# Sixteen like steps a turn in a stage of attention and scans, with outputs summed over pairs of heads

## The diff under test

A step always has one piece of a projection (three matmuls), which runs five pieces ahead of the scores, and one scan with its decay and its product with C. The outputs are spread too: each step does the three matmuls of one head and one row tile. Two heads are summed in the bank, in two steps that follow each other, and VectorE then adds the bank to the residual; so a turn has eight such sums and additions in place of four. The first piece of a turn's outputs is done in the last step of its own turn. The residual has two buffers, one sequence each, and the output weights are loaded in two halves, each when its pair of heads is done. The diff, cut (the semaphore counts of the loads and of `o_high` change likewise):

```diff
     SCALE = float(HD) ** -0.5
     HP, HB, ADD_LAG = 2, 8, 4
     T_LAG, V_LAG = 5, 6
-    OUT0 = V_LAG
-    PROJECT = {0: [(1, 0)], 1: [(1, 1)], 2: [(1, 2), (1, 3)], 5: [(2, 0), (2, 1)], 6: [(2, 2), (2, 3)],
-               10: [(3, k) for k in range(KT)], 12: [(4, 0)], 13: [(4, 1)], 14: [(4, 2), (4, 3)]}
+    Q_LEAD = ST + 1
     Q_OUT = {3: 1, 7: 2, 11: 3, 15: 4}
-    SCANS = [0, 0, 1, 1, 0, 1, 2, 2, 2, 2, 2, 1, 1, 1, 0, 0]
-    FIRST_SCAN = [sum(SCANS[:i]) for i in range(STEPS + 1)]
+    PAIRS, PH = 2, GH // 2
+    GROUPS = PAIRS * ST
+    OUT0 = STEPS - 1
     with ExitStack() as ctx:
         sb = lambda n, s, d=F32: ctx.enter_context(nc.sbuf_tensor(n, s, d))
         ps = lambda n: ctx.enter_context(nc.psum_tensor(n, [P, T], F32))
...
         o_s = sb("o_s", [P, GH, 2, T], F32R)
-        xa = sb("xa", [P, ST, T])
+        xa = sb("xa", [P, 2, ST, T])
...
-            def load_wo(it):
-                h0 = it % TPB * GH
-                sp.dma_start(wo_s[:].bitcast(F32), scr.wo[h0:h0 + GH].rearrange("h p two f -> p h two f"))\
-                    .then_inc(wo_in, 16)
+            def load_wo(it, pair):
+                h0, h = it % TPB * GH + pair * PH, slice(pair * PH, pair * PH + PH)
+                sp.dma_start(wo_s[:, h].bitcast(F32), scr.wo[h0:h0 + PH].rearrange("h p two f -> p h two f"))\
+                    .then_inc(wo_in[pair], 16)
+
+            def load_xa(b):
+                sp.dma_start(xa[:, b % 2], x[b].rearrange("(s p) f -> p s f", p=P)).then_inc(x_in, 16)
+
+            def store_x1(b):
+                sp.dma_start(scr.x1[b], xa[:, b % 2]).then_inc(x1_st, 16)
 
             def load_bc(n):
...
                                 sp.wait_ge(xk_in, 16 * (b + 1))
                             load_xk(b + 1)
                     if j == 2 and it:
-                        sp.wait_ge(out_ps, it * ST + 4)
-                        load_wo(it)
-                    if j == 3 and new and b:
-                        sp.wait_ge(acc, it * ST + 1)
-                        sp.dma_start(scr.x1[b - 1], xa[:]).then_inc(x1_st, 16)
-                        sp.wait_ge(x1_st, 16 * b)
-                        sp.dma_start(xa[:], x[b].rearrange("(s p) f -> p s f", p=P)).then_inc(x_in, 16)
+                        sp.wait_ge(out_ps, it * GROUPS + ST)
+                        load_wo(it, 0)
+                    if j == 2 and it % TPB == 1 and b + 1 < B:
+                        if b:
+                            sp.wait_ge(x1_st, 16 * b)
+                        sp.wait_ge(x_in, 16 * (b + 1))
+                        load_xa(b + 1)
+                    if j == 3 and it:
+                        sp.wait_ge(out_ps, it * GROUPS + GROUPS)
+                        load_wo(it, 1)
+                    if j == 0 and it % TPB == 1 and b:
+                        sp.wait_ge(acc, (it - 1) * GROUPS + 1)
+                        store_x1(b - 1)
             for k in range(KT):
                 sp.wait_ge(m_add, TURNS * PIECES - KT + k + 1 + HB)
...
@@ -751,15 +763,21 @@
                 pe.matmul(ops[:], v_s[:, t * P:t * P + P], pt_s[:, t % 2], start=t == 0, stop=t == ST - 1)\
                     .then_inc(pv, 1)
 
-            def output(u, s):
-
-                if s == 0:
-                    pe.wait_ge(o_lo, u.g4 + 1)
-                    pe.wait_ge(wo_in, u.it * 16)
-                pe.wait_ge(acc, u.g4 + (s - ST + 1))
+            def output(u, i):
+
+                n = (i - OUT0) % STEPS
+                back = 0 if i == OUT0 else GROUPS
+                pair, s, h = n // (2 * ST), n // 2 % ST, n // (2 * ST) * PH + n % 2
+                if n % (2 * ST) == 0:
+                    pe.wait_ge(o_lo, u.g4 + (1 + PH if pair == 0 else 1))
+                    pe.wait_ge(wo_in[pair], u.it * 16 + (16 if pair == 0 else 0))
+                if n % 2 == 0:
+                    pe.wait_ge(acc, u.g8 + (pair * ST + s - back + 1))
                 c = slice(s * P, s * P + P)
-                split_matmuls(pe, ups[:], [(o_s[:, h, HI, c], o_s[:, h, LO, c]) for h in range(GH)],
-                              [(wo_s[:, h, HI], wo_s[:, h, LO]) for h in range(GH)]).then_inc(out_ps, 1)
+                last = split_matmul(pe, ups[:], o_s[:, h, HI, c], o_s[:, h, LO, c], wo_s[:, h, HI], wo_s[:, h, LO],
+                                    n % 2 == 0, n % 2 == 1)
+                if n % 2 == 1:
+                    last.then_inc(out_ps, 1)
 
             def body(u):
                 if u.first:
@@ -767,6 +785,7 @@
                         pe.wait_ge(xt_in[k], 16)
                         project(u, 0, 0, k)
                     pe.wait_ge(xk_in, 16)
+                    project(u, 0, 1, 0)
                 if not u.tail:
                     slot = u.it // TPB % 2
                     slot = slot if u.first or u.final else pe.snap(slot)
@@ -777,15 +796,15 @@
                         scores(u, slot, i)
                     if u.has(i - T_LAG):
                         transpose(u, i - T_LAG)
-                    for j, k in PROJECT.get(i, ()):
-                        if u.has(j * ST) and not u.tail:
-                            if j == GH and k == 0:
-                                pe.wait_ge(xk_in, (u.it + 1) // TPB * 16 + 16)
-                            project(u, after if j == GH else slot, j, k)
+                    j, k = divmod(i + Q_LEAD, KT)
+                    if u.has(j * ST) and not u.tail:
+                        if j == GH and k == 0:
+                            pe.wait_ge(xk_in, (u.it + 1) // TPB * 16 + 16)
+                        project(u, after if j >= GH else slot, j, k)
                     if u.has(i - V_LAG):
                         values(u, i - V_LAG)
-                    if not u.first and OUT0 <= i < OUT0 + ST:
-                        output(u, i - OUT0)
+                    if (i == OUT0 and not u.tail) or (i != OUT0 and not u.first):
+                        output(u, i)
 
             turns(pe, body)
 
...
                         o_high(u, (i - V_LAG - ST) // ST)
                     if not u.tail:
-                        for k in range(FIRST_SCAN[i], FIRST_SCAN[i + 1]):
-                            decay(u, k)
+                        decay(u, i)
                         exps(u, i)
                         if u.has(i - 1):
                             normalise(u, i - 1)
...
-            def add_out(u, s):
-                if s == 0:
+            def add_out(u, i):
+                n = i // 2 - GROUPS
+                if i == 1:
                     dve.wait_ge(x_in, (u.it - 1) // TPB * 16 + 16)
-                dve.wait_ge(out_ps, u.g4 + (s + 1))
-                dve.wait_ge(acc, u.g4 + (s - ST + 1))
-                dve.tensor_tensor(xa[:, s], ups[:], xa[:, s], ALU.add).then_inc(acc, 1)
+                dve.wait_ge(out_ps, u.g8 + (n + 1 + GROUPS))
+                dve.wait_ge(acc, u.g8 + (n + 1))
+                slot = (u.it - 1) // TPB % 2
+                xs = xa[:, slot if u.tail else dve.snap(slot), i // 2 % ST]
+                dve.tensor_tensor(xs, ups[:], xs, ALU.add).then_inc(acc, 1)
 
             def scan(u, k):
                 dve.wait_ge(m_da, u.g16 + (k + 1))
@@ -910,12 +931,11 @@
                     if not u.tail:
                         if u.has(i - 1):
                             row_scale(u, i - 1)
-                        for k in range(FIRST_SCAN[i], FIRST_SCAN[i + 1]):
-                            scan(u, k)
-                            if u.has(k - 1):
-                                times_c(u, k - 1)
-                    if not u.first and OUT0 <= i < OUT0 + ST:
-                        add_out(u, i - OUT0)
```

More of the change, by code:

```diff
@@ L580, in attention_and_scan @@
         hps = [ps(f"hps{k}") for k in range(HP)]
[L581 to L584, removed]
+        names = ("xk_in x_in x1_st q_ps q_hi q_lo s_ps smax p_exp rc p_nrm t_ps pt_sb pv o_hi o_lo out_ps acc "
+                 "m_da m_dbu m_scan m_prod m_add").split()
+        (xk_in, x_in, x1_st, q_ps, q_hi, q_lo, s_ps, smax, p_exp, rc, p_nrm, t_ps, pt_sb, pv, o_hi, o_lo,
+         out_ps, acc, m_da, m_dbu, m_scan, m_prod, m_add) = [
             ctx.enter_context(nc.semaphore("a_" + n)) for n in names]
@@ L588, in attention_and_scan @@
         dt_in, y_in, y_st = several("dt_in", KT), several("y_in", KT), several("y_st", KT)
-        xt_in = several("xt_in", KT)
+        xt_in, wo_in = several("xt_in", KT), several("wo_in", PAIRS)
         block = ctx.enter_context(nc.Block())
@@ L639, in _ @@
             load_wq(GH)
-            load_wo(0)
-            sp.dma_start(xa[:], x[0].rearrange("(s p) f -> p s f", p=P)).then_inc(x_in, 16)
+            for pair in range(PAIRS):
+                load_wo(0, pair)
+            load_xa(0)
             for it in range(TURNS):
@@ L683, in _ @@
                 store_y(B - 1, k)
-            sp.wait_ge(acc, TURNS * ST + 1)
-            sp.dma_start(scr.x1[B - 1], xa[:]).then_inc(x1_st, 16)
+            sp.wait_ge(acc, TURNS * GROUPS + 1)
+            store_x1(B - 1)
             sp.wait_ge(x1_st, 16 * B)
```

(27 more changed lines are left out.)

## What the kernel has to compute

```python
def attention(Q_input, Wq, Wk, Wv, Wo):            # H, HD = 16, 128
    Q = (Q_input @ Wq).reshape(b, s, H, HD)
    K, V = Q_input @ Wk, Q_input @ Wv
    scores = jnp.einsum('bshd,btd->bhst', Q, K) * SCALE
    attn = jax.nn.softmax(scores, axis=-1)
    head_out = jnp.einsum('bhst,btd->bshd', attn, V)
    return head_out.reshape(b, s, H * HD) @ Wo

def step(state, inp):                              # 16 states, 512 channels, 512 positions
    d, b, c, u = inp
    state = state * jnp.exp(d[..., None] * A) + (d * u)[..., None] * b[:, None, :]
    return state, jnp.einsum('bdn,bn->bd', state, c)

x = x + attention(layernorm(x), Wq, Wk, Wv, Wo)
x = x + scan_block(ctx, layernorm(x), ...)
x = x + mixture_of_experts(layernorm(x), ...)
```

## The kernel as it stood

| | before |
| --- | --- |
| time, median of 3 (lowest to highest) | 2430.35 us (2429.75 to 2431.34) |
| the profiled execution: its own time, and its span | 2429.99 us, 2428.3 us |
| busy share of the span, TensorE matmuls / VectorE / ScalarE / GpSimd | 86% / 63% / 52% / 48% |
| mean granted clock of TensorE | 0.948 of full speed |

### One profiled run, no edit

The page is one execution under the profiler, slowest core; times in us unless marked ns, Lnnn a source line. Parts: engine busy times, 40 slices in busy tenths (PEclk is TensorE's granted clock), DMA queues, the critical chain, the costliest instruction groups (busy, mean ns, idle before and its releaser), DMA issues. The chain is left out here.

```text
span 2428.3 us, 31509 instructions
## 1 busy us (share of the span) xinstructions
PE 2088.2 (86%) x9028; PEld 1540.8 (63%) x9028; DVE 1517.7 (63%) x2606; ACT 1257.5 (52%) x2368; POOL 1154.6 (48%) x893
## 2 busy tenths in 40 slices
PE   5654488888888888888887599989999999999998
PEld 3322255555655566655654477768888887888886
DVE  5886577777777777767774655325555555555554
ACT  3444377676666666666674433224444444444442
POOL 1643466656665666656663033324444443444441
PEclk8766699999999999999999799999999999999999
DMA  8763722245223532243222522112332222332223
GB/s 270 249 222 149 288 109 93 104 160 193 91 104 126 189 136 82 84 169 131 102 78 78 192 88 87 53 65 85 93 95 88 87 86 78 94 88 86 86 86 147
DMA packets 135608, 296.99 MB, mean 122 GB/s; under 512 B 12096, under 2 KB 67392, under 8 KB 131088
## 3 DMA queue, kind: packets, MB, share of 16 engines
q1 hardware_dynamic: 135568, 296.52, 35.7%
HBM read 234.09 MB, written 62.39 MB: 122 GB/s over the span
## 5 line engine op out<-in xcount | busy, mean ns | idle before, releaser
L1610 POOL TENSOR_TENSOR rc<-rt,cwb 128x512 f32<-128x512 f32 x256 | 332.6, 1299 | 467.2 <-ACT rt L1588 464.4
L934 POOL TENSOR_TENSOR hb<-mam_s,bcs 128x512 f32<-128x512 f32 x256 | 329.2, 1286 | 255.4 <-DMA bcs<-s_bc 181.7
L942 POOL TENSOR_TENSOR mam_s<-mam_s,hb 128x512 f32<-128x512 f32 x256 | 328.5, 1283 | 154.4 <-DVE hb L895 114.1
L890 DVE TENSOR_TENSOR_SCAN hps<-hps,hb 128x512 f32<-128x512 f32 x256 | 312.6, 1221 | 76.4 <-ACT hps L832 73.1
L1623 DVE TENSOR_TENSOR hf<-rc,rt 128x512 f32<-128x512 f32 x256 | 179.0, 699 | 264.9 <-POOL rc L1610 264.9
L1588 ACT ACTIVATE rt<-z 128x512 f32<-128x512 f32 x256 | 152.7, 596 | 298.2 <-PE z L37 251.2
L832 ACT ACTIVATE hps<-mam_s,a_neg 128x512 f32<-128x512 f32 x256 | 178.1, 696 | 220.3 <-DVE hb L895 218.3
L869 DVE TENSOR_REDUCE nmax<-sps 128x1 f32<-128x512 f32 x256 | 175.4, 685 | 157.3 <-PE sps L37 157.3
L751 PE MATMUL ops<-pt_s,v_s 128*128 128x512 f32 x512 | 264.7, 599 | 9.7 <-DMA v_s<-s_v 8.1
L741 PE MATMUL tps<-ident,p_s 128*128 128x128 f32 x1024 | 162.7, 282 | 127.8 <-ACT pt_s L818 125.6
L741 PEld LDWEIGHTS tps<-ident,p_s 128*128 128x128 f32 x1024 | 114.0, 141 | 212.9 <-ACT pt_s L818 164.3
(11 more groups left out here) (244 smaller groups left out, 4493.7 us busy)
## 6 DMA issues: line engine op xcount, KB each, us to landing
wq_s<-s_wq SPq DMA_DIRECT2D x64, 512.0 KB, 4.7
bcs<-s_bc SPq DMA_DIRECT2D x64, 512.0 KB, 3.9
wo_s<-s_wo SPq DMA_DIRECT2D x16, 2048.0 KB, 8.6
w_nat<-in_L_ffn_w SPq DMA_DIRECT2D x128, 256.0 KB, 4.6
cwb<-s_cw SPq DMA_DIRECT2D x64, 512.0 KB, 4.5
s_wo<-wo_sp SPq DMA_DIRECT2D x4, 2048.0 KB, 7.3
s_xk<-xk SPq DMA_DIRECT2D x4, 2048.0 KB, 7.6
s_mam<-mam SPq DMA_DIRECT2D x16, 512.0 KB, 3.3
```

What stands on the lines that cost most here:

```text
L890: dve.tensor_tensor_scan(hps[k % HP][:], hps[k % HP][:], hb[:, k % HB], 0.0, ALU.mult, ALU.add)\
L934: pool.tensor_tensor(hb[:, k % HB], mam_s[:, DTU, k % KT], bcs[:, n % 2, 0], ALU.mult).then_inc(m_dbu, 1)
L942: pool.tensor_tensor(y, y, hb[:, k % HB], ALU.add).then_inc(m_add, 1)
L1610: pool.tensor_tensor(rc[:, n % 2], rt[:, n % 2], cwb[:, q, c * T:c * T + T], ALU.mult).then_inc(c_ok, 1)
```

## On the chip

Change in run time: +2.2%.

The kernel with the change takes 2483.19 us (median of 4, 2479.7 to 2486.51) against 2430.58 us before: 1.0216 of the time before, 95% interval 1.0199 to 1.0234. It is 53 us slower, clear of no change; whether by more than 2% the interval leaves open.

What follows compares the result with a forecast made beforehand. With no engine full and TensorE's work unchanged, all gain had to come from its 8 us idle a turn; 4.4 us back a turn, 70 us in all, gave 2430 - 70 = 2360 us, range 2315 to 2425.

Steps and rivals of the forecast that it cites:

- the waits that TensorE had, some 8 us a turn: Attention and scan stage: TensorE idles 12 to 13% of a turn, about 8 us; 4.4 us a turn was expected back.
- the new outputs at nothing in its sum: Output additions: four more of 678 ns a turn on VectorE, 0.17 us a step, with no time added to the forecast.
- VectorE's load of some 3.1 us a step: Attention and scan steps: VectorE's mean 2.96 us plus 0.17 us for the added additions, staying below TensorE.
- The other side: Single output bank: each of 128 additions holds TensorE 0.8 us, only 70 us won, about 2460 us; slower had chance 0.15.
- Transposes waiting for ScalarE: Attention steps: transposes wait for ScalarE to empty their bank, 7.6 us a turn, most of TensorE's idle time.
- What the prediction held back for: Four steps a turn: VectorE splits queries before its row maximum, waiting for ScalarE 19.6 us in 24 waits, delaying later transposes.
- TensorE's busy share, 3.55 us a step: Attention and scan stage: TensorE's mean load with like steps, 0.875 x 4.06 us; none of its work is removed.

## Afterwards

### Why the prediction was wrong

**The main cause.** The change is slower because TensorE waits 154.0 us for its one output bank, the tile in which it sums the outputs: on average 1.2 us for each of 128 additions. The bank's sum is complete at the end of a step, but in VectorE's order the addition that frees it stands at the end of the next step, behind that step's row maximum, scan and product with C. With the addition moved ahead of the scan, and nothing else changed, the kernel took 2323.6 us in place of 2483.2, and the wait was 19.7 us. With it moved ahead of the product only, the kernel took 2417.5 us and the wait was 87.4 us.

**Which step failed.** The prediction was 2360 us, in a range of 2315 to 2425. It took the waits that TensorE had, some 8 us a turn, won back a bit over half of them, 70 us, and put the new outputs at nothing in its sum, because VectorE's load of some 3.1 us a step stays under TensorE's. In place of nothing they made TensorE wait 154.0 us for the bank. A load says how much work an engine has in a step; it doesn't say when in the step an instruction comes. In the trace of the kernel after, VectorE was idle when the sum in the bank was complete (0.91 us, waiting for the next scores) and started the addition 3.1 us later, by its order. The counterexample is in the kernel with the early addition: the same 128 additions of 0.68 us cost TensorE 19.7 us.

**The other side was named, at the right place.** The prediction's strongest case against itself was this bank, at 0.8 us an addition and 2460 us. It measured 1.2 us and 2483 us; the prediction saw the risk but gave being slower a chance of 0.15. It said that the addition has one step's time, and didn't work out where in that step it stands. A pair of steps (counted from 0) begins with an odd one, and the addition of a pair stands at the end of the next odd step, in which TensorE already wants the bank for the next pair. In the trace of the kernel after TensorE is ready for the bank 2.7 us after the sum is complete, and VectorE is through with the addition 3.8 us after it: first the next scores, then a row maximum, a scan and a product of 0.69, 1.21 and 0.67 us, then the addition. In the kernel before, an addition stood in the step that made the sum, and TensorE needed the bank a step later; its wait was 2.4 us in all.

**The gain was real.** Transposes waiting for ScalarE were to shrink with like steps. They did: 125.6 us before, 27.8 us with like projections and scans alone, 3.0 us with the whole change. The forecast was 70 us. Like projections and scans alone gave 56 us; with the rest of the change too and the early addition it was 107 us, more than forecast. So the rest of the change, the spread outputs with their loads and buffers, was worth 51 us (2374.8 to 2323.6) with the addition early, and cost 108 us (2374.8 to 2483.2) with it late. One instruction's place decides 160 us. What the prediction held back for was there too: where VectorE also splits queries, every fourth step, the kernel with the early addition usually took 3.89 us in place of 3.38 us; but head outputs are split there as well, and the two were not tried apart.

**TensorE's load was read a little high.** The prediction took TensorE's busy share, 3.55 us a step, as its load. With the early addition, steps in which the trace shows no wait of TensorE took 3.37 to 3.38 us. This did not decide the outcome: that kernel's mean step was 3.58 us. The Trainium skill ("Perfetto Trace Analysis", Identifying the Most-Contended Engine) says that the busy share of matmuls is not a good measure of the distance from the roofline, because pipelined instructions look smaller in the trace. The trace here agrees in that 3.55 us was not the load, but not on the direction: a matmul's row of scores lasts 0.39 to 0.40 us, with an end that the profile models, and the next row starts 0.23 to 0.24 us after its start, so the rows look larger. How much of the difference comes of that was not taken apart.

**The bank.** The Trainium skill ("Perfetto Trace Analysis", Matmuls) advises that independent groups of matmuls rotate through different banks, so that emptying one overlaps the matmuls of the next. The trace shows what one bank can cost, 154.0 us, and that it need not: with the same single bank and the addition early it was 19.7 us. A second output bank was not tried. The code of the stage has eight tiles for TensorE's results and the scans, each of 512 32-bit values in each of 128 partitions. The Trainium skill ("PSUM — Partial Sum Buffer", Specifications (TRN2)) gives eight banks of 512 32-bit values a partition; no run here shows that limit.

**What stays open.** The time differs from the kernel before by more than the two waits together: they add up to +29 us (154.0 - 2.4 against 125.6 - 3.0), and the kernel is 53 us slower. In the two profiled executions, 49.7 us apart, TensorE's idle time rose by 32.4 us, little more than those two waits give. Smaller ones came and went beside them: ahead of the first scores, which start 6.7 us later, stands a wait of 4.76 us for weights, and for the single bank of the values TensorE waits 15.2 us where it waited 1.6 us, but its wait for the load of the values (8.1 us before) is gone. The other 17.3 us are TensorE's busy time, 2105.5 us against 2088.2 for the same 9028 matmuls; why it rose is open.

### What to carry to other kernels

Where a buffer is single, don't ask whether the engine that empties it has time, but which instructions stand ahead of the emptying in that engine's order, and what they wait for; put it first in the step in which its input is ready. Even steps are worth making, but in this kernel a late release then showed almost in full in the time: 66.6 us less wait for the bank, 66 us less time. When a change that should help doesn't, compare the groups' idle columns: here one wait fell by 123 us and another rose by 152 us, which the busy shares (86% and 85%) hide.

### What the runs showed of the hardware

VectorE's rows overlap: an addition of 0.68 us is followed by the next instruction 0.60 us after its start, and a scan of 1.21 us by the product 1.12 to 1.13 us after. So the sum of its rows' durations is above the time for which they hold the engine: taking one product of 0.67 us from ahead of the addition can't win more than some 0.6 us each time, and 0.51 us was measured on average. With the addition moved ahead of the product alone, the usual step with an addition did give it, 4.22 us against 4.81 us; why the average is less was not taken apart.
